# Causal attention on one core: on TensorE, a job's transposes ahead of the scores of the second next job

**Profiler page.** How to read it: one execution, slowest core, us unless ns; L and a number is a source line. 1 busy time by engine, 2 the same in 40 slices (tenths; PEclk the granted TensorE clock), 3 DMA queues, 4 the chain that set the end, 5 groups by cost and what they waited for, 6 DMA issues and landing times. The chain is left out here.

```text
span 1872.4 us, 35723 instructions
## 1 busy us (share of the span) xinstructions
PE 1622.7 (87%) x12252; PEld 1325.2 (71%) x12252; DVE 1170.8 (63%) x2734; ACT 889.8 (48%) x1944; POOL 482.3 (26%) x467
## 2 busy tenths in 40 slices
PE   2594999999999998889869679999999999888898
PEld 2342877887778777777755368887888787777776
DVE  5721666666666625777877356666666664557776
ACT  1222666666666622322213356666666664222222
POOL 1302334333333211300002243444434430120000
PEclk9796999999999998999988889999999999989999
DMA  3497233233333320000000101111111112200000
GB/s 92 47 101 130 82 95 94 93 95 91 96 89 97 90 81 28 28 1 1 1 1 1 39 23 37 56 44 52 40 51 45 51 40 60 74 0 12 12 9 15
DMA packets 53164, 98.00 MB, mean 52 GB/s; under 512 B 5826, under 2 KB 32082, under 8 KB 53076
## 3 DMA queue, kind: packets, MB, share of 16 engines
q1 hardware_dynamic: 53076, 96.84, 20.1%
HBM read 85.03 MB, written 11.80 MB: 52 GB/s over the span
## 5 line engine op out<-in xcount | busy, mean ns | idle before, releaser
L1192 DVE CUSTOM_DVE_ANT_0 attend_sim<-attend_s,attend_bias,attend_ns 128x384 f32<-128x384 f32 (+7 forms) x384 | 312.1, 813 | 258.4 <-PE attend_s L1006 181.5
L1129 ACT ACTIVATE attend_sim<-attend_sim,attend_nmax 128x1024 f32<-128x1024 f32 (+7 forms) x512 | 395.3, 774 | 49.6 <-DVE attend_nmax L1192 40.9
L1013 PE MATMUL attend_t<-keep_ident,attend_sim 128*128 128x128 f32 x2304 | 343.5, 276 | 26.1 <-ACT attend_sim L1129 22.6
L1013 PEld LDWEIGHTS attend_t<-keep_ident,attend_sim 128*128 128x128 f32 x2304 | 267.5, 141 | 91.9 <-ACT attend_sim L1129 63.9
L1124 ACT ACTIVATE attend_pt<-attend_t 128x512 f32<-128x512 f32 (+3 forms) x384 | 188.0, 490 | 265.3 <-PE attend_t L1013 263.2
L1006 PE MATMUL attend_s<-layer_ka,attend_qa 128*128 128x512 f32 (+2 forms) x768 | 274.3, 411 | 35.8 <-DVE attend_nmax L1192 22.7
L1047 PE MATMUL attend_o<-attend_pt,layer_v 128*64 128x128 f32 x4608 | 281.3, 276 | 7.9 <-DVE attend_pt L1170 6.2
L1047 PEld LDWEIGHTS attend_o<-attend_pt,layer_v 128*64 128x64 f32 x4608 | 251.4, 137 | 30.7 <-issue 30.7
L1006 PE MATMUL attend_s<-layer_kb,layer_qb 128*128 128x512 f32 (+2 forms) x768 | 227.2, 350 | 0.0
L1170 DVE COPY attend_pt<-attend_t 128x512 f32<-128x512 f32 (+3 forms) x384 | 211.6, 551 | 4.3 <-PE attend_t L1013 3.1
L1006 PEld LDWEIGHTS attend_s<-layer_ka,attend_qa 128*128 128x128 f32 x768 | 126.1, 191 | 79.2 <-DVE attend_nmax L1192 42.3
(11 more groups left out here) (223 smaller groups left out, 2528.8 us busy)
## 6 DMA issues: line engine op xcount, KB each, us to landing
attend_rows<-scratch SPq DMA_DIRECT2D x32, 512.0 KB
bias_table<-early_table SPq DMA_DIRECT2D x1, 9216.0 KB, 95.6
attend_bias<-in_fside_16xSxS SPq DMA_DIRECT2D x8, 1024.0 KB, 6.2
keep_square<-bias_table SPq DMA_DIRECT2D x8, 1024.0 KB, 5.0
attend_bias<-in_fside_16xSxS SPq DMA_DIRECT2D x8, 896.0 KB, 5.2
attend_bias<-in_fside_16xSxS SPq DMA_DIRECT2D x8, 768.0 KB, 6.1
attend_bias<-bias_table SPq DMA_DIRECT2D x8, 768.0 KB, 4.3
attend_bias<-in_fside_16xSxS SPq DMA_DIRECT2D x8, 640.0 KB, 4.4
```

The source lines that it names most:

```text
L1013: last = nc.tensor.transpose(t_ps[slot_of(g)][:, u * P:(u + 1) * P], sim[m % RING][:, (first + u) * P:(first + u + 1) * P], ident[:, :])
L1129: nc.scalar.activation(sim[m % RING][:, 0:width], sim[m % RING][:, 0:width], ACT.Exp, bias=nmax[:, t:t + 1], scale=-1.0, accum_out=rsum[:, ...
L1192: nc.vector.tensor_tensor_reduce(sim[m % RING][:, 0:width], s_ps[short][:, 0:width], tile, -1.0, ns0[:, t:t + 1], ALU.add, ALU.min, nmax[: ...
```

**Starting point.**

| what | value |
|---|---|
| time before, median of 2 runs | 1868.38 us (1867.57 to 1869.18) |
| time of the profiled execution | 1874.2 us |
| its span in the profile | 1872.4 us |
| TensorE matmuls busy, share of the span | 1622.7 us, 87% |
| VectorE busy | 1170.8 us, 63% |
| ScalarE busy | 889.8 us, 48% |
| L1006 scores, first operand: TensorE idle just before them | 35.8 us, of it 22.7 until VectorE's maximum |
| L1013 transposes of the probabilities: TensorE idle just before them | 26.1 us, of it 22.6 until ScalarE's exponential |

**Task.**

```python
q = (xn @ Wq).reshape(b, n, H, DH).transpose(0, 2, 1, 3) * scale
kv = xn @ Wkv
k, v = (kv[..., :DH], kv[..., DH:])
...
sim = jnp.einsum('bhid,bjd->bhij', q, k)
...
sim = sim + bias
...
sim = jnp.where(causal_mask, neg, sim)
...
attn = jax.nn.softmax(sim, axis=-1)
out = jnp.einsum('bhij,bjd->bhid', attn, v)
```

**Change tried.** In the loop over the jobs of a pass, the wait for the exponential of job m and the transposes of job m move ahead of the scores of job m + 2. The instructions and their waits stay as they were.

```diff
@@ -1058,16 +1058,16 @@
 
             def body(c, items, first, last):
                 for m in range(JOBS):
+                    pe.wait_ge(p_ready, scored(c, m))
+                    for g, kind, k, x, y in events_of(items, m):
+                        if kind == "probs":
+                            turn(c, g, m, x, y, first)
                     if m + 2 < JOBS:
                         pe.wait_ge(scores_done, scored(c, m))
                         score(c, m + 2)
                     elif not last:
                         pe.wait_ge(scores_done, scored(c, m))
                         score(c + 1, m + 2 - JOBS)
-                    pe.wait_ge(p_ready, scored(c, m))
-                    for g, kind, k, x, y in events_of(items, m):
-                        if kind == "probs":
-                            turn(c, g, m, x, y, first)
                     if m % 4 == 0:
                         if m:
                             weigh(c, m // 4 - 1, items)
```

**Effect.** The kernel now needs 12.2% more time.

The kernel became slower: 2096.37 us (2092.74 to 2100.0) against 1868.38 us, a ratio of 1.1218 with a 95% interval of 1.1183 to 1.1253. That is 228 us more; between the two profiled spans it is 218.5 us (2090.9 and 1872.4). The forecast had the direction and the mechanism, but its 2030 us and its range up to 2090 us were too low.

A forecast was written before the change was run, and what follows sets the result against it. TensorE was taken to bound the attention, busy 500.73 of 537 us. A loss of 1.1 to 1.3 us per four jobs, over 128 steps, gave 140 to 170 us more: 2030 us, range 1980 to 2090.

The forecast's parts named there:

- the direction and the mechanism: Attention loop: slower by over 2% (chance 0.94), as short jobs must cover a long job's latency and TensorE idles.
- The chain of the widest job: 1024-wide jobs, transposes through scores, reduction and exponential: 5.1 us for two jobs, TensorE idle about 2.7 us of it.
- The time of four jobs after the change: Attention loop: about 10.5 us at the widest place, 9.3, 9.7 and 8.4 us at narrower ones, 9.5 on average.
- The time of four jobs before the change: First layer's attention: 537 us for eight passes of 32 jobs, so about 8.4 us for four jobs.
- the ramps: Parts of the 537 us attention window; taking them out raised the predicted loss per four jobs from 1.1 to 1.3 us.
- The rival that the forecast named, earlier freed buffers: Waits before scores (35.8 us) vanish, chain stays hidden: about 1840 us; no own chance, within 2% 0.04, faster 0.02.

**Why the direction was right and the time too low.**

**Main cause.** In the traces TensorE's matmuls follow the order of the program, and the new order puts a long job's transposes right behind one short job, where before the transposes of the long job ahead of it and the scores of the next long job stood in between as well. The chain from a long job's scores over VectorE's reduction and ScalarE's exponential to its transposes, 1.36 + 1.33 + 1.29 = 4.0 us for 1024 columns, is then no longer covered, and TensorE idles up to 2.4 us for every long job between whose scores and transposes no weighted sums stand. Idle time before the transposes rose from 26.1 to 244.7 us. With the new order for long jobs alone the kernel took 2105.28 us, for short jobs alone 1881.08 us, against 1868.38 us before and 2096.37 us with both: the long jobs' order is the loss. That the exponential is the link that most often ends the wait shows with the long jobs' exponential cut to 128 columns in one of the two attention layers: TensorE's idle time there fell from 117.7 to 94.7 us. Right behind it stands VectorE's copy out of PSUM, which ends most of the waits that are left. When TensorE waits here, its weight loads wait too, and nothing behind them in the program fills the gap. Kernel after, the transposes of a 1024-wide job and the scores behind them (start us, duration us, engine, line, operation, count, idle time before and what ended it):

```profile
348.96 0.86 PEld L1013 LDWEIGHTS attend_t<-keep_ident,attend_sim 128*128 128x128 f32 x8 [2.57 <-ACT attend_sim L1129]
348.96 1.09 PE L1013 MATMUL attend_t<-keep_ident,attend_sim 128*128 128x128 f32 x8 [2.36 <-ACT attend_sim L1129]
...
349.81 0.71 PE L1006 MATMUL attend_s<-layer_ka,attend_qa 128*128 128x512 f32 x2
```

The Trainium skill, "TensorE: Matmul & The Clock Gate", section "Step-by-step: what each phase is for", says that this engine pulls weight loads ahead but keeps matmuls in program order; the trace agrees as far as that the scores behind the waiting transposes start only after the wait, 0.85 us after the transposes' start, in the row at 349.81 us.

**The chain of the widest job: right.** The forecast had 5.1 us from one long job's transposes to the next; the trace has 5.13 us. It expected about 2.7 us of idleness in that loop; the wait is 2.36 us.

**The time of four jobs after the change: right within 2%, in part by luck.** The forecast was 9.5 us on average; 587.9 us over 63 groups of four jobs is 9.33 us. But by an estimate given below, 0.3 us of the 9.33 is the cost of a lower clock, which the forecast did not have. At full clock four jobs would then take about 9.0 us, and the forecast's 9.5 was some 5% too long.

**The time of four jobs before the change: the step that failed.** The forecast divided a window of 537 us around the attention stage by 64 groups of four jobs and took 8.4 us, or about 8.2 without the ramps at its ends. From the first to the last weighted sums it is 482.7 / 63 = 7.66 us in the first layer and 477.7 / 63 = 7.58 us in the second. The window chosen was too wide: its ends belong to the start of the attention, before the first weighted sums, and to the last sums and the next stage, as these two windows of the kernel before show (window, its length, busy us and instructions of TensorE's matmuls, its weight loads, VectorE, ScalarE and GpSimd, then TensorE's granted clock, DMA share, GB/s):

```profile
175.00:192.90 17.90, 12.13 (x56) 9.81 (x57) 7.74 (x17) 7.00 (x17) 7.57 (x10) 0.66 0.24 77
675.60:712.00 36.40, 35.08 (x181) 31.06 (x182) 3.39 (x10) 4.48 (x3) 2.35 (x1) 0.96 0.44 124
```

In 54 us there are 237 matmuls, where the 482.7 us between them hold 4388. So the ramps are 54 us, where the forecast had allowed about 12, and the loss for four jobs was put at 1.1 to 1.3 us. It is 105.2 / 63 = 1.67 us in the first layer and 109.9 / 63 = 1.74 in the second. Over 128 groups that is about 219 us in place of 140 to 170. With 7.6 us in place of 8.2, and all else as it stood, the forecast's sum would have been (9.5 - 7.6) x 128 = 243 us, a time near 2110 us, which is within 1% of the measured one.

**The clock: a smaller term that the forecast did not have.** After the change TensorE's granted clock falls to the lower of its two levels (1.2 GHz of 2.4) for short stretches inside the two attention windows (0.97 and 0.96 on average, against 1.00 before). Kernel after, a window around one such stretch and one inside it (columns as above), and eight transposes in it:

```profile
412.00:416.00 4.00, 2.72 (x11) 2.53 (x12) 1.44 (x4) 2.24 (x6) 0.21 (x1) 0.64 0.70 259
413.50:416.00 2.50, 2.50 (x11) 2.31 (x11) 0.00 (x0) 0.74 (x3) 0.00 (x0) 0.50 0.70 268
```

```profile
413.28 1.96 PE L1013 MATMUL attend_t<-keep_ident,attend_sim 128*128 128x128 f32 x8 [1.55 <-ACT attend_sim L1129]
```

The eight transposes take 1.96 us here and 1.09 us at full clock; TensorE had idled 1.55 us just before. Two neighbouring passes of 32 jobs, with two such stretches and with one:

```profile
350.91:426.99 76.08, 61.01 (x564) 50.71 (x563) 40.68 (x100) 42.25 (x100) 22.58 (x28) 0.96 0.25 76
426.99:501.54 74.55, 59.48 (x564) 49.36 (x563) 40.68 (x100) 42.27 (x100) 22.57 (x28) 0.98 0.26 78
```

The second stretch costs 1.53 us, all of it busy time. No pass of the kernel after is without one, and the two attention windows hold 24 to 25 of them, so an estimate of their cost is 24.5 x 1.53 = 37 us. That is a sixth of the loss. It comes with the new waits: before the change, and with the long jobs' exponential shortened, the clock was 1.00 over these windows. TensorE's idle time, 182.7 us more in the two windows, is the larger part of the loss. The cost of the clock was not measured by itself.

**The rival that the forecast named, earlier freed buffers.** Earlier transposes free buffers sooner and so shorten the waits before the scores. With the chain still hidden behind other work, the time would have been near 1840 us. Its gain is in the profile, 35.8 to 13.1 us of idleness before the scores, but this gain is about a tenth of what the transposes now wait.

**What to carry to other kernels.**

On an engine that keeps its program order, write down what stands between a producer and the consumer that closes its loop through other engines, and add up the cover for the worst pair, not the average: here long and short jobs alternate, and a long latency was left to be covered by a short job. Moving a consumer ahead by one job shortens that cover by a whole job, even if its data is ready in the old order. And take the time of a loop from marks inside it, such as the first and the last of a repeated group; a window set by eye around the stage gave a loop time 7 to 10% too long. As the loss is a small difference of two loop times, it came out a quarter to a third too small.

**What the runs showed of the hardware.**

The granted clock fell now and then in a stage in which TensorE was busy for 80% of the time (469.37 of 587.9 us): it was 0.97 and 0.96 over the two attention windows, with short stretches at the lower of the two levels (1.2 GHz), and eight transposes took 1.96 us there in place of 1.09. Waits of 1.5 to 2.4 us for a long job's exponential stood between its matmuls. Not every such wait was followed by a lower clock: after 2.36 us the transposes at 348.96 us took 1.09 us. In the order before, with 24 to 29 us of idle time in all and single waits of up to 1.5 us, the clock was 1.00 over both windows. With the exponential of the long jobs cut to 128 columns in the second layer, in the order after, it was 1.00 there too (546.0 us, 451.28 us of it busy, with single waits of up to 1.8 us).
